# Graph network kernel: the edge attribute products on POOL instead of DVE

**Profiler page.** One profiled execution on the slowest core, in us unless ns is written; L12 is line 12 of the kernel. 1 busy time (PEld: TensorE's weight loads), 2 busy tenths in 40 slices (PEclk: granted clock), 3 DMA queues, 4 the chain that ended last, 5 costly groups with the idle time before them and its releaser, 6 DMA issues.

```text
span 1532.9 us, 21977 instructions
## 1 busy us (share of the span) xinstructions
PE 1198.2 (78%) x8769; PEld 855.4 (56%) x8769; DVE 825.4 (54%) x1302; ACT 560.9 (37%) x2048; POOL 90.3 (6%) x163
## 2 busy tenths in 40 slices
PE   0257776776666565675999999999999999999994
PEld 0135554554444343453677666777766666666672
DVE  2899999999999999993232100121100022422233
ACT  1658686867777686561100100000000000003223
POOL 0111010101010211100000000000000000000000
PEclk9978787877878787887999999999999999999997
DMA  6355655556463533346556566546788888754430
GB/s 107 98 128 185 236 200 179 214 165 231 135 225 126 212 132 135 152 171 223 151 167 183 160 187 190 173 140 223 268 286 293 289 287 292 273 175 123 130 110 17
DMA packets 137011, 282.50 MB, mean 184 GB/s; under 512 B 18567, under 2 KB 89980, under 8 KB 130678
## 3 DMA queue, kind: packets, MB, share of 16 engines
q1 hardware_dynamic: 132674, 271.33, 52.7%
q10 hardware_dynamic: 4204, 9.32, 2.5%
HBM read 199.03 MB, written 81.60 MB: 183 GB/s over the span
## 4 chain that ended last, share of the span: by engine, by line
PE 51%; DVE 39%; ACT 3%; issue 3%; SPq 2%; DMA 1%; ACTq 0%; DVEq 0%
PE banks L678 44%; DVE arena L938 9%; DVE arena L897 6%; DVE arena L963 4%; DVE arena L935 3%; DVE arena L933 3%; DVE arena L934 3%; DVE arena L893 2%; SPq L272 2%; DVE arena L886 2%; DVE r_t L888 2%; ACT arena L491 1%; PE banks L691 1%; DVE arena L905 1%; DVE r_t L911 1%
## 5 line engine op out<-in xcount | busy, mean ns | idle before, releaser
L678 PE MATMUL banks<-arena 125*128 125x375 bf16 (+3 forms) x3500 | 548.8, 316 | 33.8 <-ACT arena L491 18.3
L678 PEld LDWEIGHTS banks<-arena 125*128 125x128 bf16 (+1 forms) x3500 | 382.6, 110 | 194.2 <-ACT arena L491 26.2
L592 PE MATMUL banks<-arena 128*128 128x375 bf16 x650 | 235.3, 373 | 122.9 <-issue 100.7
L411 ACT CAST arena<-banks 128x750 bf16<-128x750 f32 (+1 forms) x225 | 167.6, 745 | 139.1 <-PE banks L595 135.8
L491 ACT COPY arena<-banks 128x375 f32<-128x375 f32 (+1 forms) x60 | 22.2, 423 | 442.4 <-PE banks L678 442.4
L594 PE MATMUL banks<-arena 128*128 128x125 bf16 x650 | 159.6, 246 | 0.0
L595 PE MATMUL banks<-arena 128*128 128x125 bf16 x650 | 159.5, 245 | 0.0
L592 PEld LDWEIGHTS banks<-arena 128*128 128x128 bf16 x650 | 73.1, 112 | 139.4 <-issue 107.1
L938 DVE TENSOR_TENSOR arena<-arena,fb 128x1664 bf16<-128x1664 bf16 (+2 forms) x150 | 144.3, 1016 | 0.0
L678 PE MATMUL banks<-arena,xa 125*128 125x375 f32 x500 | 133.8, 426 | 4.2 <-ACT arena L491 4.2
L572 PE MATMUL gx<-arena 125*128 125x364 bf16 x425 | 86.2, 365 | 59.0 <-DVE arena L897 59.0
(11 more groups left out here) (196 smaller groups left out, 1393.1 us busy)
## 6 DMA issues: line engine op xcount, KB each, us to landing
arena<-sim_sum SPq DMA_DIRECT2D x50, 1562.5 KB, 6.6
arena<-count_all SPq DMA_DIRECT2D x75, 781.2 KB, 4.4
sim_sum<-arena SPq DMA_DIRECT2D x25, 1562.5 KB, 8.8
arena<-in_edge_attr SPq DMA_DIRECT2D x24, 952.0 KB
count_all<-arena SPq DMA_DIRECT2D x25, 781.2 KB, 3.4
count_ctrl<-arena SPq DMA_DIRECT2D x25, 781.2 KB, 5.0
arena<-count_ctrl SPq DMA_DIRECT2D x25, 781.2 KB, 4.4
countsT<-in_L_gnn_wt_w ACTq DMA_DIRECT2D x16, 512.0 KB, 7.3
```

The source lines that it names most:

```text
L411: nc.scalar.copy(st_c[b % 2][:, :, lo:hi, :], ps[:, 0:hi - lo, B:3 * B].rearrange("p c (m n) -> p m c n", n=B)).then_inc(S["set_out"], 1)
L592: nc.tensor.matmul(to[:, 0:3 * B].rearrange("p (k n) -> p k n", n=B), hot[:, SRC, i, :], hot[:, HI:CTL + 1, i, 0:B], start=first, stop=Fal ...
L678: last = nc.tensor.matmul(acc[h][:, 0:HALF[h]].rearrange("p (b n) -> p b n", n=B), lhs, piece[:, lo:hi, r, :], start=(s == 0 and p3 == 0), ...
```

**Old kernel.**

| | before |
|---|---|
| time, median of 3 runs | 1533.42 us (1531.05 to 1534.92) |
| profiled execution: its time, its span | 1534.67 us, 1532.9 us |
| PE busy | 1198.2 us (78%) |
| DVE busy | 825.4 us (54%) |
| ACT busy | 560.9 us (37%) |
| POOL busy | 90.3 us (6%) |
| chain that ended last | PE 51%, DVE 39%, ACT 3%, issue 3% |

**Computes.**

```python
q = _l2norm(question_emb[0], axis=0)
edge_sim = _l2norm(edge_attr, axis=1) @ q       # (53125, 128) @ (128,)
...
for _ in range(NUM_LAYERS):                     # 2
    msgs = x[src] * edge_sim[:, None]
    x_new = jax.ops.segment_sum(msgs, dst, num_segments=num_nodes)
    x_new = x_new / deg
    x = ALPHA * x + (1.0 - ALPHA) * x_new
```

**Modification.** The multiplication of a chunk's attributes by the normalised question vector moves from DVE's loop to POOL's loop. There it stands behind the similarities of chunk i+1 and ahead of the clamp of the squared norms. POOL waits once, before its loop, for the normalised vector; DVE signals that vector on a semaphore and no longer waits for it itself. DVE keeps its wait for the product and the reduction that follows.

```diff
@@ block.gpsimd
             nc.gpsimd.iota(iot_i[:, 128:129], pattern=[[1, 1]], base=0, channel_multiplier=1).then_inc(S["iota_done"], 1)
+            pool.wait_ge(S["q_ready"], 1)
             for i in range(FIRST, LAST):
...
                     pool.wait_ge(S["square_done"], n + 1)
+                    nc.gpsimd.tensor_tensor(attr_buf[n % 3][:, 0:w, :], attr_buf[n % 3][:, 0:w, :],
+                                            q_n[:, :].unsqueeze(1).to_broadcast([B, w, D]), ALU.mult).then_inc(S["prod_done"], 1)
                     if n >= 2:
                         pool.wait_ge(S["norm_out"], n - 1)
@@ block.vector
-            step(v.tensor_scalar(q_n[:, :], q_bc[:, :], q_s[:, 3:4], None, ALU.mult))
+            v.tensor_scalar(q_n[:, :], q_bc[:, :], q_s[:, 3:4], None, ALU.mult).then_inc(S["q_ready"], 1)
...
                 n = i + 2
                 if 0 <= n < NC:
                     w = JS[n]
-                    dve.wait_ge(S["square_done"], n + 1)
-                    v.tensor_tensor(attr_buf[n % 3][:, 0:w, :], attr_buf[n % 3][:, 0:w, :],
-                                    q_n[:, :].unsqueeze(1).to_broadcast([B, w, D]), ALU.mult).then_inc(S["prod_done"], 1)
                     dve.wait_ge(S["prod_done"], n + 1)
```

**After the run.** The edit cost 6.2% of the run time.

| | before | after |
|---|---|---|
| time, median | 1534.14 us (4 runs, 1531.05 to 1534.92) | 1629.44 us (4 runs, 1629.09 to 1629.63) |
| ratio | | 1.0625, 95% interval 1.0607 to 1.0643 |
| span of the profiled execution | 1532.9 us | 1627.5 us |

The kernel is 6% slower. First the page after: the busy line of its first part, the slices of DVE and POOL, and the three groups that touch the product: POOL makes it, DVE and ACT read it (idle time stands behind the bar, with what ended it).

A forecast was written before the change was run, and what follows sets the result against it. DVE was taken to bound the adjacency-block stage; its wait of 6.5 us in place of 2.4 adds 4.1 us in each of 24 full chunks, 97 us on the kernel before, giving 1630 us, range 1604 to 1650.

The forecast's parts named there:

- DVE sets the pace of the first stage: Building of the adjacency blocks, 60 to 630 us: DVE busy 556 of 570 us, one chunk taking it 24.94 us.
- The work leaves DVE's stream but not its path: Each of 26 chunks: the 2.36 us product leaves DVE's stream, but DVE's next instruction, the reduction, waits for it.
- The wait starts only with the reciprocal: POOL's program: chunk i+2's product stands behind chunk i+1's similarities, which wait for DVE's reciprocal, so POOL can't start ahead.
- The chain per chunk: DVE's wait before its reduction: 6.5 us in place of 2.4, or 4.1 us more in each of 24 full chunks.
- POOL's small product for the similarities: Similarity product on POOL: should fall from 2.22 to 0.22 us, its length read as a block behind DVE's product.
- The large product takes POOL 4.7 us: 2176 elements on POOL: 4.7 us taken from an estimate of 3.8 to 5.6, two to three memset-like accesses.
- ACT's later start costs nothing: ACT's half of the dot products starts later, but ACT has 7 us idle per chunk; nothing added.
- The way to a gain: Product ready before DVE's reduction: DVE saves 24 times 2.36 us, kernel ends at 1477 us; faster given 0.02.

**Why the prediction was right, and where one step missed.**

The prediction was 1630 us, and 1629.44 us was measured. Its steps one by one:

- **DVE sets the pace of the first stage, in which the edges are turned into dense matrices.** Right. DVE was busy for 556 of 570 us before. Every microsecond added between its reciprocal and its reduction came out at the end: the chunk went from 24.94 to 28.84 us, and 24 times 3.90 us is 93.6 us of the 94.6 us by which the profiled span grew. The small pieces come to 1.6 us more, which leaves 0.6 us unexplained: 2.7 us for the short last chunk and 2.4 us at the start, where a DVE operation of 0.60 us takes 2.98 us beside POOL's first product, less 1.4 us saved in the first chunk's product and 2.1 us of a wait of DVE for TensorE that is gone.
- **The work leaves DVE's stream but not its path.** Right, and this is the main cause of the loss. In the changed kernel DVE stands idle for 152.6 us ahead of its reductions, 24 times about 6.2 us and once 3.8 us, until POOL's product is there. DVE is 54.8 us less busy, and none of it is a gain.
- **The wait starts only with the reciprocal, because the product stands behind the similarities.** Right, as to this order. With the product left on DVE and only made to wait for POOL's similarities, the kernel took 1574.5 us: order alone is 40 us. The other 55 us are the slower engine, 4.78 us in place of 2.42 us, 24 times.
- **The chain per chunk: two handovers of 0.2 us, 1.4 us for the similarities, 4.7 us for the product, 6.5 us in all in place of 2.4.** Close. The wait shown is 6.20 us. The handovers had no row behind them and measured 0.08 us (reciprocal to POOL) and 0.04 us (product to reduction), the similarities 1.30 us, the product 4.78 us. The growth was put at 4.1 us a chunk and is 3.90 us. And 24 times 4.1 us is 98 us, where the prediction wrote 97.
- **POOL's small product for the similarities (17 columns) takes 2.2 us only because DVE's large one (2176 columns) blocks it.** Right. In the changed kernel it takes 224 ns, and 224 ns too with the product on DVE but started later. The Trainium skill (SBUF — State Buffer, Who interferes with whom) says that a VectorE instruction with two SBUF inputs and a GpSimd instruction that reads SBUF exclude each other; the traces agree.
- **The large product takes POOL 4.7 us.** It took 4.78 us. The way to it was weak: a middle of two bounds from a memset of 0.87 ns per element, which only writes, with a range from 3.8 to 5.6 us that is worth 24 times 1.8 = 43 us of the total. The upper end gives some 1653 us, beyond the stated range of 1604 to 1650 us. That it landed within 0.1 us is luck as far as this argument goes, and the total owes its closeness to it: the error of 2 us in the loss is small against those 43 us. The Trainium skill (GPSIMD Engine Reference, Performance versus the Vector engine) gives 4497 ns for 2048 fp32 columns, an estimate of 4.78 us for 2176; the trace agrees.
- **ACT's later start costs nothing.** Right within what can be seen: ACT waits 94.5 us in all for POOL's product, while DVE has no wait for ACT in that stage beyond 4.3 us in the short recurrent unit computed once at its start, which it had before too.
- **The way to a gain: if the product were ready early, DVE would save its 57 us and the kernel end at 1477 us.** This step, the strongest way to the other side, was wrong, though no term of the forecast rested on it. With the product moved ahead of the similarities in POOL's program it is ready in time and DVE's wait is gone, yet the kernel took 1573.4 us. The 57 us are given back, and more, because the engines block each other: a DVE operation of 0.18 us takes 2.57 us, one of 0.95 us takes 5.54 us, since neither goes on before POOL's product ends. In the profiled execution DVE's remaining operations are shown 90 us longer in all. With POOL given only ACT's half of the product, so that DVE waits on no semaphore for it, the kernel took 1560.2 us, still 26 us more than before. The blocking had been seen and was applied to POOL's small product alone, not to DVE.

So the main cause of the 95 us is that DVE, which sets the pace, now waits for a chain on a slower engine: 40 us for the similarities ahead of the product, 55 us for the product's own length. The order can be mended; what then comes to light, at 1573 us, is that POOL's product and DVE's operations on two SBUF tensors don't overlap.

**What to carry to other kernels.**

Moving an operation off the engine that sets the pace gains only if that engine's next instruction doesn't wait for it; follow both programs from the last thing the engine sends to the first thing it waits for, and sum that chain with the other engine's times. Even where the wait can be hidden, ask whether the two engines can run at the same time: an operation of 17 columns that takes ten times as long as its neighbours of the same shape (2219 against 224 ns here) is a sign that they can't. A product of 4.78 us on POOL that DVE does in 2.36 us is then a loss where it shuts DVE out for its whole length. Where 2.2 us of it ran beside a reduction and a read of PSUM, DVE still lost 2.4 us (2.57 against 0.18 us), as much as it had saved. Whether a place with more such work beside it would pay was not run.

**What the runs showed of the hardware that was not expected.**

- The block between the two engines goes both ways. With the product on POOL ahead of the similarities, one product, shown from 294.64 us on, took 9.98 us, more than 5 of them while DVE ran six operations on two SBUF tensors back to back. Another, from 319.22 us on, got in between two such operations, and DVE's next one, of 0.95 us alone, took 5.54 us. What decides whether POOL gets in between them stays open.
- In the same kernel, while POOL's product ran, DVE still did a reduction of SBUF (1.02 us) and an operation with one input in PSUM (1.06 us) at their usual lengths. But with the product split between the engines, POOL doing ACT's half and DVE its own, a tensor_scalar of 26 bf16 columns, with a single tensor as input, was held: 2.18 us in the mean over 22 chunks, where an equal one right behind it takes 0.22 us. The Trainium skill (SBUF — State Buffer, Who interferes with whom) says that a copy, cast or tensor_scalar in a two-port mode contends as well and that tensor_reduce never does on this chip; the traces of the two kernels agree. Which mode that instruction ran in, no trace shows.
- A blocked instruction looks busy in the profile, on POOL and on DVE: DVE's share of busy time with the product moved ahead (55% of the span, though 59 us of products had left it, and 54% before) is no measure of its work. Only the mean of a group beside its undisturbed mean, or its shortest instance, shows the block.
